# Expert loops with gate rows spread by DMA, the low part on VectorE and one bias product; fewer and merged unit loads; whole causal value products

## What was changed

In the experts stage the gates are stored to DRAM at the end of route, and SyncE loads each expert's row of 512 gates to all 128 partitions, into a ring of 5 (f0) or 4 (f1) buffers, when the buffer's last reader has read it. The product that spread the gates is gone. `low` is taken by VectorE, one pair after its multiplication, and GpSimd has no part in the stage. The bias comes in by one fp32 product instead of three bf16 ones. In route the gates are turned as fp32 instead of as three bf16 pieces. In attention a unit is loaded by 12 DMAs instead of 18, prepare loads units 0 and 1 only and begins with them after the third block, and units 2 and 3 are loaded in the core. In the two causal cores with row maxima the value product is no longer cut in halves, and stands behind the fourth head's scores with the row-maximum products spread over the first two parts of a step.

```diff
@@ constants, unit loads @@
-EARLY = {3: (0, 1), 5: (2, 3)}
-FIRST_UNITS = sum(EARLY.values(), ())
+EARLY = {2: (0, 0), 3: (0, 1), 4: (1, 0), 5: (1, 1)}
...
-    parts = [(s, part, (BW - q0) * cost) for s, (_, _, q0, _) in enumerate(steps) for part, cost in enumerate((4, 0, 4))]
+    parts = [(s, part, (BW - q0) * cost) for s, (_, _, q0, _) in enumerate(steps) for part, cost in enumerate(weights)]
@@ load_unit @@
-        for first, count in ((0, 3), (3, 2), (5, 1)):
...
-        for t in range(NTERM):
-            r0 = HALF * h + D * t
-            sp.dma_start(A["Q"][q][r0:r0 + D, :, :], scratch["q"][u, h, Q_TERMS[t], :, :, :]).then_inc(loaded[q], 16)
+        for piece, (first, count) in enumerate(((0, 3), (3, 2), (5, 1))):
+            rows = slice(HALF * h + D * first, HALF * h + D * (first + count))
+            sp.dma_start(A["K"][q][rows, :, :], scratch["k"][u, h, 0:count, :, :, :].rearrange("c d r n -> (c d) r n")).then_inc(loaded[q], 16)
+            sp.dma_start(A["Q"][q][rows, :, :],
+                         scratch["q"][u, h, piece, :, :, :].rearrange("d r n -> d (r n)").unsqueeze(0).broadcast_to([count, D, HG // 2 * S])).then_inc(loaded[q], 16)
@@ attention_prepare, SyncE @@
-                    for u in EARLY[n]:
-                        (load_latent_unit if latent else load_unit)(sp, A, scratch, u, loaded)
+                    u, half = EARLY[n]
+                    if latent:
+                        load_latent_unit(sp, A, scratch, u, loaded, range(half * NTERM // 2, (half + 1) * NTERM // 2))
+                    elif half == 0:
+                        load_unit(sp, A, scratch, u, loaded)
@@ attention_core (the latent core's loads change in the same way) @@
-    HEAD_OF = (0, 2, 1, 3)
+    PARTS = ((0, 2), (1,), (3,), ()) if causal else ((0, 2), (1, 3), ())
+    VALUE = len(PARTS) - 1
-    every, early, split_step = beside_of(steps, rows)
+    every, early, split_step = beside_of(steps, rows, (4, 4, 0, 0) if causal else (4, 0, 4))
...
-                if u + 2 < UNITS and u + 2 not in FIRST_UNITS:
-                    sp.wait_ge(pv_done, NS * (u - 1))
+                if u + 2 < UNITS:
+                    if u >= 2:
+                        sp.wait_ge(pv_done, NS * (u - 1))
                     load_unit(sp, A, scratch, u + 2, loaded)
...
             def in_halves(s):
-                return len(values[s]) == 1 and steps[values[s][0] % NS][2] < BW // 2
+                return not causal and len(values[s]) == 1 and steps[values[s][0] % NS][2] < BW // 2
...
-                        elif values[s]:
+                        elif part == VALUE and values[s]:
                             value_at(u, values[s][-1], general, first=not in_halves(s))
@@ route @@
+            for n in range(NB):
+                sp.wait_ge(gt_ready, n + 1)
+                at = slice(n * BW, (n + 1) * BW)
+                sp.dma_start(w["gates"][0:ne, at], R["GT"][0:ne, at]).then_inc(R["gates_stored"], 16)
+                if n == 0:
+                    sp.wait_ge(R["gates_stored"], 16)
+                    for e in range(F["gate_ring"]):
+                        spread_gate(sp, w, R, 0, e)
...
-                    mm = pe.transpose(psG[n % 2][:, t * P // 2:(t + 1) * P // 2].bitcast(BF16), pieces[:, n * TB + t, :], C["ident16"][:, :])
+                    mm = pe.transpose(psG[n % 2][0:GW, t * P:(t + 1) * P], gate[:, n * TB + t, :], C["ident"][:, :])
...
-                nc.scalar.activation(R["GT"][:, n * BW:(n + 1) * BW], psG[n % 2][:, 0:BW // 2].bitcast(BF16), ACT.Copy).then_inc(gt_ready, 1)
+                nc.scalar.activation(R["GT"][:, n * BW:(n + 1) * BW], psG[n % 2][0:GW, :], ACT.Copy).then_inc(gt_ready, 1)
@@ spread_gate, new; in route, VectorE no longer splits gate and b2 into bf16 pieces nor writes "spread" @@
+def spread_gate(sp, w, R, n, e):
+    slot = e % len(R["spread_loaded"])
+    row = w["gates"][e:e + 1, ds(n * BW, BW)].rearrange("e n -> (e n)")
+    sp.dma_start(R["spread"][:, slot, :], row.partition_broadcast(P)).then_inc(R["spread_loaded"][slot], 16)
@@ experts, SyncE @@
+            def refill(n, e):
+                sp.wait_ge(hs_ready, RA + NP * n + chunks * (e + 1))
+                spread_gate(sp, w, R, n + (e + RG) // NG, (e + RG) % NG)
+            sp.wait_ge(R["gates_stored"], 16 * NB)
+            with sp.Fori(0, NB - 1) as n:
+                for e in range(NG):
+                    refill(n, e)
...
@@ experts, TensorE @@
-                    for b in range(3):
-                        pe.matmul(psY[p][:, :], R["b2p"][:, b, :], R["GT"][:, ds(n * BW, BW)], start=b == 0, stop=False)
+                    pe.matmul(psY[p][:, :], w["b2s"][0:NE, :], R["GT"][0:NE, ds(n * BW, BW)], start=True, stop=False)
...
-                if c == 0:
-                    if not (first(n) and e < 2):
-                        pe.wait_ge(hs_ready, RA + NP * n + chunks * (e - 1))
-                    pe.matmul(psG[(NE * p + e) % 2][:, :], R["spread"][:, e, :], R["GT"][:, here], start=True, stop=True).then_inc(g_full, 1)
@@ experts, VectorE @@
+            def take_low(n, k):
+                dve.wait_ge(high_ready, NP * n + k + 1)
+                nc.vector.tensor_tensor(low[:, k % RH, :], hs[:, k % RA, :], high[:, k % RH, :].bitcast(F32), ALU.subtract).then_inc(low_ready, 1)
             def pair(n, p, k):
                 e, _ = pairs[k]
                 dve.wait_ge(h_ready, NP * n + k + 3)
-                dve.wait_ge(low_ready, NP * n + k + 1)
-                dve.wait_ge(g_full, NE * n + e + 1)
-                nc.vector.tensor_tensor(hs[:, k % RA, :], h[:, k % RA, :], psG[(NE * p + e) % 2][:, :], ALU.mult).then_inc(hs_ready, 1)
+                if e < NG:
+                    dve.wait_ge(spread_loaded[e % RG], NG // RG * 16 * n + 16 * (e // RG + 1))
+                    nc.vector.tensor_tensor(hs[:, k % RA, :], h[:, k % RA, :], spread[:, e % RG, :], ALU.mult).then_inc(hs_ready, 1)
+                else:
+                    nc.vector.tensor_copy(hs[:, k % RA, :], h[:, k % RA, :]).then_inc(hs_ready, 1)
+                if k > 0:
+                    take_low(n, k - 1)
+                elif not first(n):
+                    take_low(n - 1, NP - 1)
@@ experts, GpSimd: its program (take_low's work) is gone @@
@@ feed_forward, build @@
-    "f0": dict(gated=15, experts=16, chunks=1, act=ACT.Relu, top=3, ring=8, lag=4),
-    "f1": dict(gated=8, experts=9, chunks=4, act=ACT.Gelu_apprx_tanh, chosen=2 * B * S, ring=6, lag=4),
+    "f0": dict(gated=15, experts=16, chunks=1, act=ACT.Relu, top=3, ring=8, lag=4, gate_ring=5),
+    "f1": dict(gated=8, experts=9, chunks=4, act=ACT.Gelu_apprx_tanh, chosen=2 * B * S, ring=6, lag=4, gate_ring=4),
...
+    scratch["gates"] = nc.dram_tensor("scratch_gates", [GW, B * S], F32, kind="Internal").ap()
```

More of the change, by code:

```diff
@@ L136, in before_in_ring, with beside_of @@
     return x - slots if x >= slots else -1 - (uses - 1 - x) % slots
-def beside_of(steps, rows):
-    parts = [(s, part, (BW - q0) * cost) for s, (_, _, q0, _) in enumerate(steps) for part, cost in enumerate((4, 0, 4))]
-    beside = [[[] for _ in range(3)] for _ in steps]
+def beside_of(steps, rows, weights):
+    parts = [(s, part, (BW - q0) * cost) for s, (_, _, q0, _) in enumerate(steps) for part, cost in enumerate(weights)]
+    beside = [[[] for _ in weights] for _ in steps]
     left = [sum(w for _, _, w in parts[k + 1:]) for k in range(len(parts))]
@@ L169, in load_unit, with load_latent_unit @@
     for h in range(2):
-        for first, count in ((0, 3), (3, 2), (5, 1)):
-            r0 = HALF * h + D * first
-            sp.dma_start(A["K"][q][r0:r0 + D * count, :, :],
-                         scratch["k"][u, h, 0:count, :, :, :].rearrange("c d r n -> (c d) r n")).then_inc(loaded[q], 16)
-        for t in range(NTERM):
-            r0 = HALF * h + D * t
-            sp.dma_start(A["Q"][q][r0:r0 + D, :, :], scratch["q"][u, h, Q_TERMS[t], :, :, :]).then_inc(loaded[q], 16)
-def load_latent_unit(sp, A, scratch, u, loaded):
+        for piece, (first, count) in enumerate(((0, 3), (3, 2), (5, 1))):
[3 more added lines that the diff above has]
+                         scratch["q"][u, h, piece, :, :, :].rearrange("d r n -> d (r n)").unsqueeze(0).broadcast_to([count, D, HG // 2 * S])).then_inc(loaded[q], 16)
+def load_latent_unit(sp, A, scratch, u, loaded, terms=range(NTERM)):
     q = u % RING_Q
-    for t in range(NTERM):
+    for t in terms:
         for name, dst, piece in (("ql", A["Q"], Q_TERMS[t]), ("kl", A["K"], K_TERMS[t])):
@@ L663, in attention_core @@
         for s in range(NS):
[L664 to L667, removed]
+            for part, heads in enumerate(PARTS):
+                for j in heads:
+                    number("exp", (u, s, j))
                 for kind, b in beside(u, s, part):
@@ L700, in attention_core @@
         x_biased = sem("x_biased")
-        NLOAD = 2 * (NTERM + 3)
+        NLOAD = 2 * 2 * 3
         M_LOAD = 16 * 2 * MAX_ROWS
         def probs_ready(u, s):
```

(94 more changed lines are left out.)

## The computation

```python
x = x + L0_attn_a(layernorm(x))   # causal, 16 heads of 8
x = x + L0_ffn(layernorm(x))      # 15 experts of 128 hidden, top 3, relu, and a shared one
x = x + L0_attn_b(layernorm(x))   # causal, latent, rope
x = x + L0_ffn(layernorm(x))
x = x + L1_attn_a(layernorm(x))   # causal
x = x + L1_ffn(layernorm(x))      # 8 experts of 512 hidden, gelu, and a shared one
x = x + L1_attn_b(layernorm(x))   # not causal, rope
x = x + L1_ffn(layernorm(x))
# an expert layer, cw (or gate) being zero where an expert was not chosen:
h = act(einsum('nd,edh->neh', xt, eW1) + eb1)
ye = einsum('neh,ehd->ned', h, eW2) + eb2
out = shared(xt) + einsum('ned,ne->nd', ye, cw)
```

## The kernel as it stood

| | before |
|---|---|
| median of 3 runs | 4276.86 us (4268.08 to 4278.99) |
| the profiled execution | 4280.29 us, its span 4278.2 us |
| mean granted TensorE clock | 0.902 |
| PE busy | 3586.5 us (84%) |
| ScalarE (ACT) busy | 2869.9 us (67%) |
| VectorE (DVE) busy | 2673.5 us (62%) |
| GpSimd (POOL) busy | 1544.5 us (36%) |
| DMA | 110.40 MB, mean 26 GB/s |

### One profiled run, no edit

The page is one execution under the profiler, slowest core; times in us unless marked ns, Lnnn a source line. Parts: engine busy times, 40 slices in busy tenths (PEclk is TensorE's granted clock), DMA queues, the critical chain, the costliest instruction groups (busy, mean ns, idle before and its releaser), DMA issues. The chain is left out here.

```text
span 4278.2 us, 72695 instructions
## 1 busy us (share of the span) xinstructions
PE 3586.5 (84%) x24820; PEld 1861.5 (44%) x24970; DVE 2673.5 (62%) x4207; ACT 2869.9 (67%) x5382; POOL 1544.5 (36%) x1676
## 2 busy tenths in 40 slices
PE   3888888974999798678888499996699999849998
PEld 2333336741222576223333377773122222337776
DVE  4777755443666744477777744445888998464444
ACT  3577766754888476347777278883488888738887
POOL 0122214741222277312222078883000000008887
PEclk8899987987999799879999599998699999959999
DMA  3010100003331000200100100002000000000000
GB/s 117 9 32 24 32 2 21 0 30 96 53 53 29 21 1 4 89 10 24 32 24 9 45 1 1 0 1 83 22 16 24 17 24 17 23 23 1 0 0 20
DMA packets 83300, 110.40 MB, mean 26 GB/s; under 512 B 25478, under 2 KB 63260, under 8 KB 81764
## 3 DMA queue, kind: packets, MB, share of 16 engines
q1 hardware_dynamic: 82600, 106.30, 9.4%
q0 software_dynamic: 384, 0.08, 0.0%
HBM read 75.89 MB, written 28.93 MB: 25 GB/s over the span
## 5 line engine op out<-in xcount | busy, mean ns | idle before, releaser
L1901 POOL TENSOR_TENSOR f_low<-f_hs,f_high 128x512 fp32r<-128x512 f32 x832 | 1074.1, 1293 | 494.2 <-ACT f_high L1842 456.7
L1884 DVE TENSOR_TENSOR f_hs<-f_h,f_psS 128x512 f32<-128x512 f32 x832 | 572.1, 688 | 693.1 <-ACT f_h L1848 690.3
L1013 DVE TENSOR_REDUCE a_halfmax<-a_row 128x2 f32<-128x1024 f32 (+3 forms) x768 | 702.4, 954 | 260.7 <-PE a_row L845 168.6
L974 ACT ACTIVATE a_prob<-a_st 128x512 f32<-128x512 f32 (+3 forms) x1536 | 653.6, 494 | 168.2 <-PE a_st L910 154.4
L1848 ACT ACTIVATE f_h<-f_psH,f_b 128x512 f32<-128x512 f32 x832 | 573.5, 689 | 269.8 <-PE f_psH L83 269.7
L1013 DVE TENSOR_REDUCE b_halfmax<-b_row 128x2 f32<-128x1024 f32 x512 | 588.5, 1217 | 73.9 <-PE b_row L835 73.9
L974 ACT ACTIVATE b_prob<-b_st 128x512 f32<-128x512 f32 x1024 | 545.0, 600 | 60.8 <-PE b_st L910 44.5
L1842 ACT ACTIVATE f_high<-f_hs 128x512 fp32r<-128x512 f32 x832 | 518.0, 623 | 0.9 <-DVE f_hs L1884 0.9
L81 PE MATMUL f_psY<-f_high,f_W2h 128*128 128x512 f32 x832 | 403.5, 485 | 2.6 <-POOL f_low L1901 2.6
L880 PE MATMUL a_acc<-a_prob,a_V 128*32 128x256 f32 (+3 forms) x4096 | 385.6, 450 | 0.2
L799 POOL TENSOR_SCALAR_AFFINE_SELECT a_prob<-a_prob 128x512 f32<-128x512 f32 x256 | 164.3, 642 | 565.4 <-ACT a_prob L974 565.4
(11 more groups left out here) (360 smaller groups left out, 4838.7 us busy)
## 6 DMA issues: line engine op xcount, KB each, us to landing
a_Q<-scratch_q SPq DMA_DIRECT2D x384, 32.0 KB
f_stage<-in_f_W SPq DMA_DIRECT2D x4, 2304.0 KB
scratch_q<-a_piecesq SPq DMA_DIRECT2D x48, 128.0 KB
scratch_k<-a_piecesk SPq DMA_DIRECT2D x48, 128.0 KB
a_K<-scratch_k SPq DMA_DIRECT2D x64, 96.0 KB
b_Q<-scratch_ql SPq DMA_DIRECT2D x96, 64.0 KB
b_K<-scratch_kl SPq DMA_DIRECT2D x96, 64.0 KB
b_Q<-scratch_q SPq DMA_DIRECT2D x192, 32.0 KB
```

What stands on the lines that cost most here:

```text
L974: nc.scalar.activation(prob[:, s % RING_P, j, q0:BW], st[n % ST][:, q0:BW], ACT.Exp, scale=scale).then_inc(st_read, 1)
L1013: nc.vector.tensor_reduce(halfmax[:, v % 2, pr::HG // 2, qt, half], row[n % RS][:, :, 0:width], AX_X, ALU.max).then_inc(row_read, 1)
L1884: nc.vector.tensor_tensor(hs[:, k % RA, :], h[:, k % RA, :], psG[(NE * p + e) % 2][:, :], ALU.mult).then_inc(hs_ready, 1)
L1901: nc.gpsimd.tensor_tensor(low[:, k % RH, :], hs[:, k % RA, :], high[:, k % RH, :].bitcast(F32), ALU.subtract).then_inc(low_ready, 1)
```

## Expected

The prediction took TensorE to set the pace in the experts stages. Its terms, -88 (gate products) + 7 (bias) + 10 (route) - 60 (prepare) - 5 (causal cores), made -136 us, so 4140 us, range 4085 to 4195 us.

## Measured

Change in run time: -3.1%.

| | before | after |
|---|---|---|
| median | 4274.3 us (4 runs) | 4141.92 us (4135.69 to 4144.16, 4 runs) |
| the profiled execution | 4280.29 us, span 4278.2 us | 4142.65 us, span 4140.9 us |
| ratio | | 0.9689, 95% interval 0.9672 to 0.9706 |
| mean granted TensorE clock | 0.902 | 0.919 |

A forecast was written before the change was run, and what follows sets the result against it.

The forecast's parts named there:

- TensorE's lighter load in the experts stages: Experts stages: TensorE sets the pace; removing 400 gate-spreading products at 0.22 us each takes 88 us off the path.
- The bias product: Experts stages: one fp32 product of up to 0.90 us replaces three costing 0.67 us; 32 blocks give back about 7 us.
- VectorE close to the limit but not past it: Experts, f0: two VectorE operations at 0.69 us make 1.38 us a pair, against TensorE's 1.33 us and its extras.
- Prepare: Prepare stages: half the units and merged loads save 60 us: 17 first layer, 28 latent, 15 other two together.
- The strongest way to a slower kernel: Experts, f0: 256 KB spreads needing 2.3 us, not 1.5, make a block 34.5 us, not 23.6; time about 4315 us.
- The causal cores: Attention's causal cores: counted at 5 us less, unsure of sign.
- Route: Route: loses short VectorE operations but its end holds the gates' store, landing and first spreads; 10 us added for four layers.

## Afterwards

### Why the prediction was right, and where single terms were off

The forecast was 4140 us, in a range of 4085 to 4195 us, and the kernel takes 4141.92 us. The main cause is twofold: by the profiles, TensorE has 400 gate-spreading products less in the experts stages, which became 71.3 us shorter with 19 us paid back to the bias, and the prepare stages, with fewer and earlier loads between their stores, became 52.6 us shorter. These are 124 of the 137 us between the two profiles, and each half was shown by a run.

**TensorE's lighter load in the experts stages, as forecast.** The prediction said that TensorE sets the pace there and that 400 gate products at 0.22 us come off the path. With everything in attention changed and the experts left as before, the kernel took 4211.34 us, 0.9836 of before; the whole change stands at 0.9689. So experts and route together are worth 1.5%, some 63 us. With, on top of that, the low part moved to VectorE but the gate product kept, the time stayed at 0.9843 of before and the experts stages, from the first product for h to the last, at 214 us in the first kind of layer and 426 us in the second, as before the change. So the move alone gains nothing; once it is made, the missing product does. The four stages fell by 71.3 us, to 189 and 414 us each, against 81 us forecast.

**The bias product, mis-sized.** The prediction put it at 0.90 us for the 0.67 us of the three it replaces, 7 us in 32 blocks. It took the 0.90 us from the duration of another fp32 product, and not from a distance between starts. In its place the product takes 1.25 us, from 1.71 us between the products around it less two at 0.23. With the product made twice, the second added 0.86 us: the product's own price was about right, and 0.39 us for a block come on top where TensorE goes from the split products to a full fp32 one and back. That makes 32 x (1.25 - 0.66) = 19 us instead of 7. The gate products were in turn worth a little more, 0.23 us each (six products of a pair take 1.39 us from start to start in the kernel after), 92 us; 92 - 19 = 73 us is close to the measured 71.3.

**VectorE close to the limit but not past it, as forecast.** Its two operations took 0.689 and 0.684 us, and it was busy for 166 of 189 us in the first experts stage, where TensorE was busy for all of it.

**What the prediction did not see: the parts need each other.** With the gates in SBUF and the low part left to GpSimd, the kernel took 4339.41 us, 1.0135 of before. The multiplication went from 0.69 to 1.70 us and GpSimd's low part from 1.29 to 1.71 us, in step with each other. So moving the low part is not a gain by itself, but without it the new gate rows and the missing product turn a gain into a loss: the attention part alone stood at 0.9836, so the experts' and route's part cost 3.0% in place of gaining 1.5%. The prediction counted the move as a load on VectorE only and named no such effect; its total came out right because the change had both parts.

**Prepare, as forecast.** The prediction said that loads between the stores in SyncE's queue make ScalarE wait for stores and hold the stage open, and expected 60 us. The four stages became 52.6 us shorter (9.5, 24.1, 13.5 and 5.5 us). With four units loaded in prepare again, by the merged DMAs, the time rose to 0.9815 of before, 54 us above after, and the four stages took 386 us against 374 before the change: all of the gain is lost, and 12 us more, whose cause is open. The prediction spoke of half the units and of merged loads as two reasons; merging kept nothing of the gain. 12 merged DMAs held the queue for 6.4 us where 18 had held it for 6.6 us. How much of the gain is due to fewer units and how much to the earlier start of their loads was not tried apart. Of the single numbers, 17 us for the first layer was too high (9.5), as ScalarE still waits 10.5 us for stores in the later part of that stage, 28 us for the latent layer was near (24.1), and the estimate of 15 us for the other two was too low (19.0).

**The strongest way to a slower kernel did not come about.** It was that a spread of 256 KB would need 2.3 us in the first kind of layer. In the first experts stage 120 of them were used in 189 us, one in 1.6 us, at 161 GB/s with the DMA engines busy for 0.77 of the time, and the multiplications waited 0.6 us for them in the whole run.

**The causal cores, probably too small.** They were counted at 5 us and of unsure sign. With their old order put back the kernel takes 0.9727 of before (0.9711 to 0.9743) instead of 0.9689 (0.9672 to 0.9706), so the sign is clear of the noise, if narrowly, but the size, 16 us, is uncertain by some 10 us. By the profiles it is 8 us: the two causal cores took 519.9 and 528.0 us in the mean of six kernels with the new order, and 525.3 and 530.8 us in the one profile with the old order put back. The 16.3 us by which the four cores differ between the profiles before and after hold a little luck, since the profile after has the shortest first core of the six, 517.0 us. The granted TensorE clock in the first causal core is 0.94 to 0.95 of 2.4 GHz with the new order and 0.91 with the old one, in both kernels that have it. That the clock is how the order gains was not tried apart.

**Route, as forecast**: 9.3 us more, where the store of the gates, its landing and the first spreads now end the stage.

The near hit of the total owes something to chance: by the two profiles, the experts' and prepare's terms were too favourable by 10 and 7 us, the cores' was too small by 11, and 6 us came in finish and between the stages, where nothing was forecast. These errors cancel.

### What to carry to other kernels

Where an engine is never idle, count its instructions in the loop and look for those that only move or repeat data; a broadcast by DMA replaced 400 products here, and nothing waited for it with a ring of five buffers and the DMA engines busy for 0.77 of the time (a shorter ring was not tried). Before an operand of VectorE moves from PSUM to SBUF, look at what GpSimd does at that time: two operations that fit side by side, 0.69 and 1.29 us, may then hold each other up, here to 1.70 us for both. In a queue shared by stores that others wait for and loads that nobody needs yet, take loads out from between the stores; packing the same data into fewer DMAs gained nothing here.

### What the runs showed of the hardware

- VectorE's product of two SBUF tensors of 128x512 f32 took 0.69 us with GpSimd at rest and 1.70 us with GpSimd's two-input subtraction of SBUF tensors running all the time; with one operand in PSUM it took 0.69 us beside the same subtraction. GpSimd's own went from 1.29 to 1.71 us. A plain fp32 copy went from 0.43 to 1.52 us.
- One fp32 product of 512 columns with 9 or 16 rows costs 0.86 us where a split product costs 0.23, runs as two instructions, and a further 0.39 us went where the kind of product changed and changed back. The Trainium skill, FP8 and Floating Point Precision, section "TensorE Precision Notes", gives four passes for true fp32; 0.86 / 0.23 = 3.7 fits that roughly.
- DMAs of 256 KB that spread one row of 2 KB over 128 partitions came one in 1.6 us in the mean (120 used in 189 us), at 161 GB/s with the DMA engines busy for 0.77 of the time.
- Merging DMAs saved the issuing queue little: 12 of 32 to 96 KB took it 6.4 us, 18 of 32 to 96 KB 6.6 us.
- The causal cores' granted clock rose from 0.91 to 0.95 and from 0.90 to 0.94 (0.93 to 0.95 over six kernels) with fewer and wider value products in another order; TensorE was busy for 409 of 472 us in the first of them, against 416 of 478 us with the old order. What of the order does it stays open.
